# A block of attention and experts: token loads ahead of row loads, and a merged output projection

**Profile.** One profiled execution on the slowest core, in us unless ns is written; L12 is line 12 of the kernel. 1 busy time (PEld: TensorE's weight loads), 2 busy tenths in 40 slices (PEclk: granted clock), 3 DMA queues, 4 the chain that ended last, 5 costly groups with the idle time before them and its releaser, 6 DMA issues.

```text
span 506.0 us, 8711 instructions
## 1 busy us (share of the span) xinstructions
PE 455.5 (90%) x3049; PEld 268.6 (53%) x3050; DVE 324.0 (64%) x610; ACT 249.2 (49%) x567; POOL 147.9 (29%) x175
## 2 busy tenths in 40 slices
PE   4498699819999999969999999999999999999987
PEld 3457588606766666735344444444444444332676
DVE  3868997503666666667867688676875868833232
ACT  2621464003333333317667676676766767667300
POOL 3380677500000000048888888400001010000000
PEclk9899799968999999968999999999999999999999
DMA  9897898984999743341174291620700000010032
GB/s 277 175 403 265 276 322 297 335 169 105 229 237 234 186 124 115 104 145 51 43 135 95 67 163 42 112 38 21 127 1 5 1 3 3 1 15 4 3 95 73
DMA packets 51800, 64.48 MB, mean 127 GB/s; under 512 B 14390, under 2 KB 44986, under 8 KB 50194
## 3 DMA queue, kind: packets, MB, share of 16 engines
q1 hardware_dynamic: 47330, 55.03, 41.8%
q0 software_dynamic: 3328, 8.54, 6.1%
q10 hardware_dynamic: 1104, 0.41, 0.3%
HBM read 37.27 MB, written 27.13 MB: 127 GB/s over the span
## 4 chain that ended last, share of the span: by engine, by line
PE 69%; DVE 10%; DMA 7%; POOL 6%; issue 4%; ACT 3%; SPq 1%; DVEq 0%
PE ps L1245 12%; PE ps L1219 11%; PE ps L1231 10%; PE ps L1144 9%; POOL sorted_tokens L549 6%; PE ps L1265 6%; DVE mx L967 5%; PE ps L1160 5%; PE ps L1040 2%; PE ps L1234 2%; PE ps L1134 2%; PE ps L1220 2%; DMA x_in<-sorted_tokens 2%; DMA x_sb<-x 2%; PE ps L1173 2%
## 5 line engine op out<-in xcount | busy, mean ns | idle before, releaser
L715 ACT ACTIVATE pt<-ps 128x512 f32<-128x512 f32 (+3 forms) x384 | 167.0, 494 | 79.9 <-PE ps L1234 55.2
L967 DVE TENSOR_REDUCE mx<-ps 128x1 f32<-128x384 f32 (+6 forms) x189 | 153.8, 864 | 52.3 <-PE ps L1220 51.3
L1245 PE MATMUL ps<-pt,vg 128*32 128x512 f32 (+3 forms) x768 | 71.9, 492 | 0.0
L572 POOL DMA_INDIRECT yg<-sorted_outputs,slot_i x32 | 32.1, 1003 | 132.4 <-DMA sorted_outputs<-y_out 123.9
L1231 PE MATMUL ps<-qs,ks 111*128 111x512 bf16 (+3 forms) x192 | 56.5, 334 | 1.8 <-DMA qs<-nr 1.0
L1231 PE MATMUL ps<-qk 111*128 111x512 bf16 (+3 forms) x192 | 55.1, 329 | 2.3 <-DMA qk<-nr 0.8
L1144 PE MATMUL ps<-w_gu,hx 128*128 x192 | 54.1, 407 | 2.5 <-ACT hx L678 1.1
L1234 PE MATMUL ps<-cbf 128*128 128x128 bf16 x256 | 52.7, 222 | 0.0
L1219 PE MATMUL ps<-qk 108*128 108x512 bf16 (+3 forms) x192 | 50.2, 328 | 1.8 <-DVE mx L967 1.3
L1220 PE MATMUL ps<-cbf 128*128 128x128 bf16 x224 | 47.9, 226 | 0.0
L932 DVE COPY y_out<-ps 128x256 f32<-128x256 f32 x48 | 20.4, 425 | 35.6 <-PE ps L1160 35.4
(11 more groups left out here) (169 smaller groups left out, 666.8 us busy)
## 6 DMA issues: line engine op xcount, KB each, us to landing
sorted_tokens<-y_out SPq DMA_DIRECT2D x12, 512.0 KB, 5.9
qk_parts<-parts SPq DMA_DIRECT2D x16, 384.0 KB, 3.6
x_in<-sorted_tokens SPq DMA_DIRECT2D x48, 128.0 KB, 4.1
sorted_outputs<-y_out SPq DMA_DIRECT2D x48, 128.0 KB, 2.4
qk<-qk_parts SPq DMA_DIRECT2D x8, 384.0 KB
w_gu<-e_gu SPq DMA_DIRECT2D x1, 2816.0 KB, 14.7
x_sb<-x SPq DMA_DIRECT2D x4, 512.0 KB, 8.7
w_dn<-e_dn SPq DMA_DIRECT2D x1, 2048.0 KB, 8.4
```

The lines of the kernel that those rows point to most:

```text
L572: g_.indirect_dma_start(out=yg[:, n % 4, :], out_offset=None, in_=ysd, in_offset=bass.IndirectOffsetOnAxis(ap=slot_i[:, k, t:t + 1], axis= ...
L715: sc.activation(pt[:, s % 4, j, lo:CH], bank(n % 3)[:, lo:CH], ACT.Exp).then_inc(s_exp, 1)
L967: last = v.reduce_max(dst, src, axis=AX.X)
L1245: ins = te.matmul(ps[32 * j:32 * j + 32, OUT_BANK * CH + lo:(OUT_BANK + 1) * CH], vg[:, par, kb, j, :], pt[:, s % 4, j, lo:CH], start=kb = ...
```

**Old kernel.**

| what | value |
|---|---|
| time, median of 3 runs (lowest, highest) | 507.65 us (507.51, 509.42) |
| profiled execution, its own time | 507.83 us |
| its span in the profile | 506.0 us |
| TensorE busy | 455.5 us, 90% |
| VectorE / ScalarE / GpSimd busy | 324.0 / 249.2 / 147.9 us |
| mean granted TensorE clock | 0.963 |
| chain that ended last, by engine | PE 69%, DVE 10%, DMA 7%, POOL 6% |
| `x_in<-sorted_tokens`, 128 KB each, from issue to landing | 4.1 us, median of 48 |

**Task.**

```python
def reference(x, ...):
    xn = layernorm(x)
    return x + attention(xn) + experts(xn)

def attention(xn):                      # b=2, s=1024, d=256, H=16, HD=16
    q, k, v = split(xn @ qkv_w.T + qkv_b)            # each (b, s, H, HD)
    scores = einsum("bqhd,bkhd->bhqk", q, k) * HD ** -0.5
    scores = where(causal, scores + slopes * rel, -1e9)
    out = einsum("bhqk,bkhd->bqhd", softmax(scores), v).reshape(b, s, d)
    return out @ out_w.T + out_b

def experts(xn):                        # E=16, F=128, K=2
    top = top_k(sigmoid(xn @ gate_w) + expert_bias, 2)   # weights normalised
    shared = silu(xn @ shared_gate_w) * (xn @ shared_up_w) @ shared_down_w
    routed = sum over e of comb[:, e] * (silu(g_e) * u_e @ experts_down[e])
    return shared + routed
```

**Patch.** Three things are changed. The loads of the first four token tiles go ahead of the loads of group 0's q/k rows, and the first head's maxima move to tiles 4 to 11. The bias of the output projection, formerly a row of its weights that met the column of ones, is added by GpSimd to `x_sb` ahead of the gathers. Odd groups put their outputs into the other 16 of every 32 partitions; after the divide VectorE adds the two groups of a pair, so a projection is two matmuls. `FINAL` puts the first sequence's projections behind its own divides, and the last group's sums are spread, inverted and put in rows for each half by itself.

```diff
-FINAL = ([("divide", n) for n in range(2 * NG - 2)] + [("project", t) for t in range(QT)]
-         + [("divide", n) for n in range(2 * NG - 2, 2 * NG)] + [("project", t) for t in range(QT, B * QT)])
-BESIDE = 2 * NG - 2 + 3
-SUMS_AT = BESIDE + 1
+FIRST_HEAD_AT = [NTH - QT + q for q in range(QT)]
+DIVIDED = [(g, half) for g in range(NG) for half in range(2)]
+FINAL = ([("divide", x) for x in DIVIDED[:NG]] + [("project", t) for t in range(QT)]
+         + [("divide", x) for x in DIVIDED[NG:-2]])
+BESIDE = len(FINAL)
+for half in range(2):
+    FINAL += [("divide", DIVIDED[half - 2])] + [("project", QT + half * QT // 2 + t) for t in range(QT // 2)]
+MERGED = [x for kind, x in FINAL if kind == "divide" and x[0] % 2]
+SUMS_AT = (NG, 2 * NG, BESIDE + 3)
...
+            sp.wait_ge(s_scat, K_TOP * TT * DMA)
...
+            for k in range(4):
+                load_tile(k, k)
             sp.wait_ge(s_g1, 4)
             sp.wait_ge(s_free, NJ)
             for piece in range(LOADS):
                 load_piece(sp, 0, piece)
 
-            sp.wait_ge(s_scat, K_TOP * TT * DMA)
...
-            for k in range(4):
-                load_tile(k, k)
...
+            sp.wait_ge(s_rec, 3)
+            rows_of_last_sums(0)
+            sp.wait_ge(s_ev, (NG - 1) * 2 + 3)
+            sp.dma_start(sums[0:P // 2, 0, NG, :], ot[0::32, NG - 1, CH:S].rearrange("j (c s) -> j c s", s=HG * S // P)
+                         ).then_inc(s_sums[3], DMA)
+            sp.wait_ge(s_rec, 4)
+            rows_of_last_sums(1)
             yv = y.rearrange("b (t p) d -> p (b t) d", p=P)
...
-                g_.tensor_copy(vg[:, par, :, :, 0:HD],
+                g_.tensor_copy(vg[:, par, :, :, HD * par:HD * (par + 1)],
...
+            for q in range(4):
+                rows = x_sb[:, 4 * q:4 * q + 4, :]
+                g_.tensor_tensor(rows, rows, ob[:, :].unsqueeze(1).broadcast_to([P, 4, D]), ALU.add).then_inc(s_ob, 1)
+            pool.wait_ge(s_ob, 4)
             for n in range(3):
                 gather(n)
...
                 if kind == "divide":
-                    o = ot[:, n // 2, n % 2 * CH:(n % 2 + 1) * CH]
+                    g, half = n
+                    o = ot[:, g, half * CH:(half + 1) * CH]
                     v.tensor_tensor(o, o, bank(4 + m % 4), ALU.mult).then_inc(s_inv, 1)
+                    if g % 2:
+                        both = ot[:, g - 1, half * CH:(half + 1) * CH]
+                        dve.wait_ge(s_inv, m + 1)
+                        v.tensor_tensor(both, both, o, ALU.add).then_inc(s_merged, 1)
...
-                        if FIRST_AT[q] == u:
+                        if (FIRST_HEAD_AT if first else FIRST_AT)[q] == u:
                             first_scores(j, q, j * QT + q, first)
...
-                    for hg in range(H // HG):
-                        ins = te.matmul(bank(4 + m % 4, D), ot[:, n // QT * 4 + hg, n % QT * P:(n % QT + 1) * P],
-                                        wo_t[:, hg, :], start=hg == 0, stop=hg == 3)
+                    pe.wait_ge(s_merged, MERGED.index((n // QT * 4 + 3, n % QT // (QT // 2))) + 1)
+                    for c in range(KC):
+                        ins = te.matmul(bank(4 + m % 4, D), ot[:, n // QT * 4 + 2 * c, n % QT * P:(n % QT + 1) * P],
+                                        wo_t[:, c, :], start=c == 0, stop=c == KC - 1)
```

More of the change, by code:

```diff
@@ L124, in constants @@
     row = np.concatenate([E - e, (e[None, :] < e[:, None]).ravel(), np.tile(P * e, E), np.repeat(np.arange(NT), E)])
-    sel = (np.arange(P)[None, :] // 32 == np.arange(3 * HG)[:, None] % HG).astype(bf)
+    sel = np.stack([(k[None, :] // 32 == np.arange(3 * HG)[:, None] % HG) & (k[None, :] % 32 // HD == par)
+                    for par in range(2)], 1).astype(bf)
     perm = np.zeros((P, P), np.float32)
@@ L134, in constants @@
         "c_coef": np.tile(coef.reshape(N_AUX, 8), (H // 2, 1)),
-        "c_sel": sel,
+        "c_sel": sel.reshape(3 * HG, 2 * P),
         "c_row": row.astype(np.float32),
@@ L151, in build @@
         x_sb = sb("x_sb", [P, TT, D])
-        wo_t = sb("wo_t", [P, H // HG, D])
+        wo_t = sb("wo_t", [P, KC, D])
+        ob = sb("ob", [P, D])
         ident = sb("ident", [P, P])
         cbf = sb("cbf", [P, 5 * P], BF16)
-        sel = sb("sel", [3 * HG, P], BF16)
+        sel = sb("sel", [3 * HG, 2 * P], BF16)
         v_sb = sb("v_sb", [P, NG, QT, HG * HD])
@@ L231, in build @@
                 w_nat = now("w_nat", [P, 6, D])
-                wo_nat = now("wo_nat", [P, KC, H // HG, HG, 32])
+                wo_nat = now("wo_nat", [P, KC, H // HG // 2, HG, 2, HD])
                 pos_t = now("pos_t", [AUXP, 2 * S], BF16)
@@ L239, in build @@
         pt = sb("pt", [P, 4, HG, CH])
-        sums = sb("sums", [P, 3, NG, HG * S // P])
-        sums_p = sb("sums_p", [P, 3, NG, HG * S // P], BF16)
+        sums = sb("sums", [P, 3, NG + 1, HG * S // P])
+        sums_p = sb("sums_p", [P, 3, NG + 1, HG * S // P], BF16)
         inv = sb("inv", [3 * HG, NG, S], BF16)
@@ L330, in build @@
         s_ev = sem("out_evacuated")
-        s_sums = [sem(f"sums_spread{i}") for i in range(3)]
+        s_sums = [sem(f"sums_spread{i}") for i in range(4)]
         s_invs = sem("inversion_step")
         s_rec = sem("sums_inverted")
-        s_invd = [sem(f"inverted_sums_in_rows{g}") for g in range(NG)]
+        s_invd = [sem(f"inverted_sums_in_rows{g}") for g in range(NG - 1)]
+        s_invl = [sem(f"inverted_sums_of_last_half{n}") for n in range(2)]
+        s_ob = sem("out_bias_added")
         s_fin = sem("final_step_ready")
+        s_merged = sem("outputs_of_two_groups_merged")
         s_inv = sem("final_bank_freed")
@@ L398, in _ @@
             sp.dma_start(eb[:, :], ebias.partition_broadcast(P)).then_inc(s_c, DMA)
-            sp.wait_ge(s_zero, 2)
[L400 to L408, removed]
+            for oc in range(KC):
+                for g in range(H // HG):
+                    sp.dma_start(wo_nat[:, oc, g // 2, :, g % 2, :],
+                                 out_w[oc * P:(oc + 1) * P, g * HG * HD:(g + 1) * HG * HD].rearrange(
+                                     "p (j d) -> p j d", d=HD)).then_inc(s_wo, DMA)
+            sp.dma_start(ob[:, :], out_b.partition_broadcast(P)).then_inc(s_wo, DMA)
+            sp.dma_start(wsd[:, :], sd_w).then_inc(s_wo, DMA)
+            sp.wait_ge(s_zero, 2)
             sp.wait_ge(s_c, DMA * N_CONST)
-            sp.wait_ge(s_wo, 4 * DMA)
+            sp.wait_ge(s_wo, 10 * DMA)
             sp.wait_ge(s_ws, 3 * DMA)
@@ L440, in _ @@
                          ).then_inc(s_wgu, DMA)
[L442 to L445, removed]
             sp.wait_ge(s_scat, K_TOP * TT * DMA)
@@ L457, in _ @@
                 load_tile(k, k)
+            sp.wait_ge(s_g1, 4)
+            sp.wait_ge(s_free, NJ)
+            for piece in range(LOADS):
+                load_piece(sp, 0, piece)
             def store_neg(g, par):
@@ L491, in _, with rows_of_sums @@
                         load_piece(sp, g + NBUF, piece)
-            for g in range(NG):
-                sp.wait_ge(s_rec, max(0, g - (NG - 3)) + 1)
+            def rows_of_sums(g):
                 for k in range(3):
@@ L497, in _, with rows_of_last_sums @@
                                  sums_p[:, k, g, :]).then_inc(s_invd[g], DMA)
+            def rows_of_last_sums(half):
+                for k in range(3):
+                    sp.dma_start(inv[HG * k:HG * (k + 1), NG - 1, half * CH:(half + 1) * CH
+                                     ].rearrange("j (c s) -> j c s", s=HG * S // P),
+                                 sums_p[0:P // 2, k, NG - 1 + half, :]).then_inc(s_invl[half], DMA)
+            sp.wait_ge(s_rec, 1)
+            for g in range(NG - 2):
+                rows_of_sums(g)
+            sp.wait_ge(s_rec, 2)
+            rows_of_sums(NG - 2)
+            sp.wait_ge(s_rec, 3)
[5 more added lines that the diff above has]
+            rows_of_last_sums(1)
             yv = y.rearrange("b (t p) d -> p (b t) d", p=P)
@@ L515, in _ @@
             g_.memset(y_out[:, :, :], 0.0).then_inc(s_zero, 1)
-            g_.memset(wo_nat[:, :, :, :, :], 0.0).then_inc(s_zero, 1)
             g_.memset(eps_t[:, :], LN_EPS).then_inc(s_zero, 1)
@@ L522, in _ @@
             link(g_.memset(vg[:, :, :, :, :], 0.0))
-            link(g_.memset(vg[:, :, :, :, HD:HD + 1], 1.0))
+            link(g_.memset(vg[:, 0, :, :, HD:HD + 1], 1.0))
+            link(g_.memset(vg[:, 1, :, :, 0:1], 1.0))
             pool.wait_ge(s_c, DMA * N_CONST)
@@ L596, in spread_sums @@
                 pool.dma_start(sums[:, 0, bass.ds(g, 1), :].rearrange("p g s -> p (g s)"),
-                               ot[HD::32, bass.ds(g, 1), :].rearrange("j g (c s) -> j (g c) s", s=HG * S // P)
-                               ).then_inc(spread, DMA)
+                               ot[(HD, 0)[g % 2]::32, bass.ds(g, 1), :].rearrange("j g (c s) -> j (g c) s",
+                                                                                 s=HG * S // P)).then_inc(spread, DMA)
```

(58 more changed lines are left out.)

**Outcome.** The edit cost 0.72% of the run time.

The change made the kernel slower: 511.90 us (median of 10, 510.72 to 514.29) against 508.49 us (median of 10, 507.24 to 510.09) on the same chip, a ratio of 1.0072 with a 95% interval of 1.0051 to 1.0094. The profiled execution after took 512.97 us, with a span of 511.2 us.

A forecast was written before the change was run, and what follows sets the result against it. No engine was taken to bound all of the kernel; three places of the change lay on the path that sets the end. 507.65 - 6.0 (front) + 10.0 (GpSimd's adds) - 12.0 (end) = 499.65, predicted as 499.7 us, range 495.0 to 504.2.

The forecast's parts named there:

- The forecast's step (10.9 us of adds, 0.9 us of slack, 10.0 us lost, never given back): Start of group 3: four bias adds of about 2.7 us on GpSimd make its values late, plus 10.0 us.
- 6.0 us at the front: Token tiles: loads ahead of group 0's rows 4.4 us less, scatters no longer sharing transfer engines 1.6 us less.
- 1.6 were put into the sum for the scatters: Token tiles: scatters that no longer share the transfer engines may give 1.6 us, an estimate.
- its slower case: Whole kernel: adds 15 us in all, group 0's late rows cost the 6 us won and 2 more; 511.7 us, slower 0.04.
- 12.0 us at the end: Tail: projections become two matmuls per tile, first eight tiles go into group 7; end at 492.2 instead of 506.0, 12.0 taken.
- The 56 and 64 rows of the tail: Tail: projections counted as 56 and then 64 matmuls at 0.22 us, to become two per tile.
- 1.8 were put into the sum: End: the last four projections were to take 1.8 us.
- 5.5 us had been put into the sum: End: from 475.2 about 5.5 us to inverted sums of the last half, before issuing their rows.

**Why the prediction was wrong.**

The forecast was 499.7 us, a gain of 8 us out of 6 us at the front, a loss of 10 us by GpSimd's adds and 12 us at the end; 511.9 us were measured against 508.5 us before. The loss came as forecast; the gains were about 2 us at the front and about 4 us at the end.

**The main cause of the slowdown, GpSimd's adds, was in the forecast, at its right size.** The four adds of the output bias stand ahead of the gathers in GpSimd's queue, and that queue ends in the copy of group 3's values. With the adds alone moved into the 120 us in which GpSimd stood idle during the token tiles, everything else as changed, the kernel took 501.73 us: the place of the adds cost 10.2 us by the medians, 9.3 us by the ratios to the kernel before (1.0072 and 0.9888). The forecast's step (10.9 us of adds, 0.9 us of slack, 10.0 us lost, never given back) held: the adds took 9.3 us, and between the end of the tiles and group 3 the trace lost 10.0 us. That it met the number so closely is luck in part: the adds were 1.6 us shorter than forecast, and the rest of the queue, from its first gather to the copy, was 1.2 us longer (99.3 us instead of 98.1). A part was left out: after TensorE had stood 5.92 us for the values, its granted clock was 0.50 (1.2 GHz) in the next 4 us, and the way from group 3 to group 7 lost another 2.3 us. With the adds early the clock stayed at 1.00 there, and that way took 126.0 us, as before (125.8).

**The step "6.0 us at the front" failed.** It took the first tile's earlier arrival as the gain. That arrival was even underrated: the last scatter landed 1.8 us sooner (1.6 were put into the sum for the scatters), the load itself took 2.1 us and not 4.1, and the tile came 8.5 us earlier, at 102.70 instead of 111.19. But the loads that now stood behind those of group 0's q/k rows were those of the next tiles: the fifth came 8.7 us after its issue, and TensorE stood 4.80 us for it. Undoing the front part alone cost 1.8 us by the medians and 2.0 us by the ratios, and GpSimd was then free of the tiles 2.3 us later; by the spread of the runs the gain can be anything from nothing to about 4 us, but not 6. With three more tiles ahead of the rows the wait went to the eighth tile, 5.86 us, and the whole took 513.23 us. So in each of the three orders that were run some tile waited for the rows; whether rows loaded bit by bit between the tiles would hide this was not tried.

The forecast had the wait, later tiles held up by group 0's rows, only in its slower case, of 511.7 us. That this lies beside the measured 511.9 us is luck: it had 15 us of adds, a loss of 2 us at the front and the full 12 us at the end, where 9.3 us, a gain of about 2 us and about 4 us were measured.

**The step "12.0 us at the end" failed, in several of its terms.** With the adds early, front and end together made the kernel 6.7 us faster by the medians, 5.7 us by the ratio; the front's 2 us taken off, some 4 us remain for the end, which was not run by itself. The traces before and after give 4.6 us (32.4 us instead of 29.1 in group 7, 22.8 instead of 30.7 behind it).

- The matmuls were miscounted. The 56 and 64 rows of the tail are eight for each tile, since a float32 matmul of the program leaves two records. A merged projection is four records, 0.88 us at 0.22 us each, and not two; four tiles are 3.5 us, where 1.8 were put into the sum.
- The projections moved into group 7 were taken as free. Before, one of them ran there, with eight records, and seven behind it; now all eight ran there, with four records each. These are 24 records more, some 5 us at 0.22 us each, against two or three divides fewer, and the group became 3.3 us longer. In a profile of the kernel with seven of them put behind the group again it took 28.2 us; whether that pays in the whole is not settled, as that kernel's times fall in two bunches around 504 and 509 us.
- The chain of the last sums was costed as if each step could start when its data were there. VectorE still had divides and merges in its queue when group 7 ended, so TensorE waited 3.47 us; and the inversion of the last half stood in VectorE's order behind the adds of two tiles that waited for those merges. It began at 496.93, and TensorE then waited 2.85 us more for the rows. From the read-out of the last output to the issue of the rows 9.7 us went by (488.43 to 498.14), where 5.5 us had been put into the sum. With the inversion put ahead of those two adds, one number changed, this took 5.4 us, and the kernel 508.05 us, 3.9 us less.
- With these waits the granted clock fell again: 0.55 from 493 to 497 us, and the last eight tiles, in two lots of four, took 5.58 and 5.38 us. Where the second wait was removed, the last four took 3.69 us.

**What moved without counting.** Beside GpSimd's adds two instructions of VectorE at the start of group 0 took 4.4 us instead of 0.5. This stood on the chain to group 0, and still nothing was won by shortening it. With the adds in 16 short pieces the two took 1.2 us and group 0 went ahead sooner, but TensorE then waited 10.2 us for group 3's values instead of 5.92, and the time was 513.27 us. In both kernels group 3's start hung on GpSimd's queue alone.

**What to carry to other kernels.**

Work given to an idle engine costs what stands behind it in that engine's queue: look for the first thing later in the queue that another engine waits for, take the slack from the trace, and put the work into the idle time, not behind it (here 10 us by place alone). A load moved to the front moves its wait to the next load behind the big transfer, so count the work in hand until then before booking the gain. When work that filled a latency is removed or made shorter, follow every engine's order through the chain that is left: an instruction placed two steps too late in VectorE's queue cost 3.9 us.

**What the runs showed of the hardware.**

Two instructions of VectorE that read and write the on-chip memory, a cast and a subtraction, did not end before the add of GpSimd that ran beside them had ended. The cast took 2.09 us, up to 220.76, and the subtraction 2.33 us, up to 223.12; the first two of GpSimd's adds, 2.3 us each from 218.34, end at about 220.7 and 223.0. With the same adds cut into 16 pieces of 0.7 us the two took 0.47 and 0.71 us, and with no add beside them 0.21 and 0.28. The instruction just ahead, with one input from the matmul's accumulators, took its 0.28 us beside the same add. The Trainium skill, SBUF — State Buffer, section "Who interferes with whom", says that the two engines share one pair of ports, an exclusive lock, and that an operation of VectorE on two inputs from this memory contends with an instruction of GpSimd that reads it, while a cast can and one with at most one such input otherwise does not; these traces agree in which instructions waited.

TensorE's granted clock was 0.50 in the 4 us behind a wait of 5.92 us, and 0.55 in the 4 us behind the wait of 3.47 us; in the kernel with seven projections behind the last group to fill TensorE's time there, where it waited twice for 1.61 us, the clock was 1.00 throughout the end, and the last four tiles of each half took 3.69 us.
